# Two-layer evaluation of 1024 rows: the first range of the last data for eight tiles at once, held-back products, an early pass moved to the end, and pairs of tiles on one semaphore

**Profiler page.** The page is one execution under the profiler, slowest core; times in us unless marked ns, Lnnn a source line. Parts: engine busy times, 40 slices in busy tenths (PEclk is TensorE's granted clock), DMA queues, the critical chain, the costliest instruction groups (busy, mean ns, idle before and its releaser), DMA issues.

```text
span 109.9 us, 2652 instructions
## 1 busy us (share of the span) xinstructions
PE 52.0 (47%) x1236; PEld 43.7 (40%) x1236; DVE 93.9 (85%) x65; ACT 13.8 (13%) x18; POOL 7.2 (7%) x12
## 2 busy tenths in 40 slices
PE   0087000000069967000029995502989705998771
PEld 0085000000069956000029994401646305988550
DVE  0269949899898957989899999999999999999941
ACT  4269993000000000000000000100000000001000
POOL 8900000000000000000000000020000000001020
PEclk9999999999999999755555599975599985589999
DMA  4999999999999999999999999999999999999500
GB/s 66 382 417 473 417 425 455 388 462 425 417 455 388 461 425 410 453 388 421 425 429 425 412 425 408 425 435 417 412 412 412 412 412 402 396 398 381 192 1 1
DMA packets 6458, 42.20 MB, mean 384 GB/s; under 512 B 784, under 2 KB 2320, under 8 KB 4144
## 3 DMA queue, kind: packets, MB, share of 16 engines
q1 hardware_dynamic: 6368, 41.95, 92.5%
q10 hardware_dynamic: 80, 0.10, 0.4%
HBM read 42.04 MB, written 0.00 MB: 383 GB/s over the span
## 4 chain that ended last, share of the span: by engine, by line
DMA 55%; PE 24%; DVE 12%; SPq 3%; issue 3%; ACT 0%
DMA raw<-wfts 45%; PE acc L372 11%; PE acc L362 11%; DMA raw<-bfts 10%; DVE raw L299 9%; SPq L205 3%; DVE raw L308 3%; SPq L203 1%; PE p_x L398 0%; PE p_l1w L354 0%; PE p_x L405 0%; DVE mixed L322 0%; ACT b_sums L259 0%; PE p_y L412 0%; DVE y_out L330 0%
## 5 line engine op out<-in xcount | busy, mean ns | idle before, releaser
L308 DVE STREAM_TRANSPOSE raw<-raw 128x2560 f32<-128x2560 f32 x16 | 44.6, 2824 | 6.1 <-DMA raw<-wfts 6.1
L299 DVE STREAM_TRANSPOSE raw<-raw 128x2560 f32<-128x2560 f32 (+6 forms) x36 | 45.2, 1325 | 0.2 <-DMA raw<-bfts 0.2
L362 PE MATMUL acc<-raw,w_diag 128*32 128x128 f32 x640 | 23.0, 314 | 37.5 <-DVE raw L308 34.8
L362 PEld LDWEIGHTS acc<-raw,w_diag 128*32 128x32 f32 x640 | 21.7, 129 | 38.7 <-issue 24.2
L372 PE MATMUL acc<-raw,w_diag 128*32 128x128 f32 (+3 forms) x528 | 23.3, 339 | 11.5 <-DVE raw L299 10.3
L372 PEld LDWEIGHTS acc<-raw,w_diag 128*32 128x32 f32 x528 | 17.1, 127 | 17.1 <-DVE raw L299 11.5
L254 ACT COPY w_diag<-w_cols 32x640 f32<-32x640 f32 x8 | 10.4, 1344 | 1.1 <-DVE w_cols L277 1.1
L257 ACT COPY w_sums<-acc 128x256 f32<-128x256 f32 x1 | 0.4, 372 | 53.4 <-PE acc L362 53.4
L228 POOL TENSOR_TENSOR mixed<-w_sums,mix 128x256 f32<-128x256 f32 x1 | 0.7, 728 | 65.7 <-ACT w_sums L257 65.7
L272 DVE COPY to_all<-small 32x128 f32<-32x128 f32 x1 | 0.7, 710 | 4.9 <-DMA small<-params 4.9
L224 POOL MEMSET w_diag<- 128x5120 f32 x1 | 4.4, 4354 | 0.0
(11 more groups left out here) (46 smaller groups left out, 14.6 us busy)
## 6 DMA issues: line engine op xcount, KB each, us to landing
raw<-wfts SPq DMA_DIRECT2D x7, 2560.0 KB, 30.9
raw<-bfts SPq DMA_DIRECT2D x9, 1280.0 KB, 20.8
raw<-bfts SPq DMA_DIRECT2D x6, 640.0 KB, 15.1
raw<-wfts SPq DMA_DIRECT2D x2, 1280.0 KB, 7.5
raw<-bfts SPq DMA_DIRECT2D x4, 480.0 KB, 17.4
raw<-bfts SPq DMA_DIRECT2D x4, 320.0 KB, 15.0
raw<-bfts SPq DMA_DIRECT2D x4, 240.0 KB, 12.2
raw<-bfts SPq DMA_DIRECT2D x4, 160.0 KB, 9.3
```

What stands on the lines that cost most here:

```text
L299: return nc.vector.transpose(part, part)
L308: nc.vector.transpose(part, part).then_inc(rows_turned, 1)
L362: done = nc.tensor.matmul(acc[0][j * Q:(j + 1) * Q, group * HALF_T * Q:(group + 1) * HALF_T * Q], w_diag[:, b].rearrange("p q s o -> p (q ...
```

**Old kernel.**

- time, median of 3 runs: 111.49 us (111.42 to 111.89)
- the profiled execution: 111.68 us, span in the trace 109.9 us
- VectorE busy: 93.9 us (85%)
- TensorE busy: 52.0 us (47%)
- DMA queue of the loads: 41.95 MB, 92.5% of the span
- transposes of bfts (line 299): 45.2 us, idle before them 0.2 us

**Task.**

```python
# wfts, bfts: (1024, 5120) f32; stm: (1024, 1); ft_w: (4, 5120); l1_w: (8, 8); l2_w: (1, 8)
w = einsum('bf,of->bo', wfts, ft_w) + ft_b
b = einsum('bf,of->bo', bfts, ft_w) + ft_b
acc  = stm * concat([w, b], 1) + (1 - stm) * concat([b, w], 1)
l1_x = clip(acc, 0, 1)
l2_x = clip(einsum('bi,oi->bo', l1_x, l1_w) + l1_b, 0, 1)
y    = einsum('bi,oi->bo', l2_x, l2_w) + l2_b        # (1024, 1)
```

**Modification.** It makes five alterations. (1) The first range (blocks 0 to 29) of the second half is multiplied for all eight tiles in one step, behind the four pieces of tiles 4 to 7, and no longer once for tiles 0 to 3 and once for tiles 4 to 7; the `SPREAD` steps ahead of it hold only blocks 30 to 79 of tiles 0 to 3. (2) The last 32 blocks of the first half (`KEPT`) are held back in four parts of eight blocks, each behind a count of turned pieces; the part multiplied ahead for six tiles shrinks from 24 to 16 blocks. (3) The early pass starts a step later, works on 32 partitions with 128 columns in single matmuls, and its last product and store stand behind the last range. (4) The w side of the sums of tiles 4 to 7 and the early pass's bias go ahead of the steps. (5) In the last range (5 blocks) two loads share a semaphore, and one transpose turns two tiles.

```diff
+LAST = len(PIECES) - HALF_T
+FIRST_BLOCKS = RANGES[0][1]
+KEPT = ((1, 48, 8), (3, 56, 8), (4, 64, 8), (5, 72, 8))
+SPREAD = ((30, 10), (40, 10), (50, 10), (60, 10), (70, 10))
 STEPS = (*((FIRST_PIECES - 1 + i, first, blocks, 0, HALF_T) for i, (first, blocks) in enumerate(SPREAD)),
-         *((FIRST_PIECES + (i + 1) * HALF_T, first, blocks, HALF_T, HALF_T)
-           for i, (first, blocks) in enumerate(RANGES)))
-FIRST_DONE = len(SPREAD) - 1
-X1_FIRST, X2_FIRST, Y_FIRST = range(FIRST_DONE + 2, FIRST_DONE + 5)
-AHEAD_B, AHEAD_T = 24, 6
+         (FIRST_PIECES + HALF_T, 0, FIRST_BLOCKS, 0, TILES),
+         *((FIRST_PIECES + (i + 2) * HALF_T, first, blocks, HALF_T, HALF_T)
+           for i, (first, blocks) in enumerate(RANGES[1:])))
+FIRST_DONE = len(SPREAD)
+X1_FIRST, X2_FIRST = FIRST_DONE + 2, FIRST_DONE + 4
+AHEAD_B, AHEAD_T = 16, 6
...
-        x1_raw = sb("x1_raw", [P, GN])
-        x2_raw = sb("x2_raw", [P, GN])
-        y_raw = sb("y_raw", [PAIRS, GN])
-        x1 = [sb(f"x1_{h}", [P, GN]) for h in range(2)]
-        x2 = [sb(f"x2_{h}", [P, GN]) for h in range(2)]
-        y_out = [sb(f"y_out{h}", [PAIRS, GN]) for h in range(2)]
+        x1_raw = sb("x1_raw", [Q, N // 2])
+        x2_raw = sb("x2_raw", [Q, N // 2])
+        y_raw = sb("y_raw", [NQ, N // 2])
+        x1 = [sb("x1_0", [Q, N // 2]), sb("x1_1", [P, GN])]
+        x2 = [sb("x2_0", [Q, N // 2]), sb("x2_1", [P, GN])]
+        y_out = [sb("y_out0", [NQ, N // 2]), sb("y_out1", [PAIRS, GN])]
...
-        tail_loaded = [sem(f"tail_loaded{k}") for k in range(len(PIECES))]
+        tail_loaded = [sem(f"tail_loaded{k}") for k in range(LAST)]
+        pair_loaded = [sem(f"pair_loaded{k}") for k in range(HALF_T // 2)]
...
+        first_out = out.rearrange("(h t q r) o -> h q t (r o)", h=2, q=NQ, r=Q)[0]
...
-                sp.dma_start(raw[1][:, tile, first * Q:(first + blocks) * Q],
-                             feats[1][:, tile, HALF_F + first * Q:HALF_F + (first + blocks) * Q]
-                             ).then_inc(tail_loaded[i], 16)
+                load = sp.dma_start(raw[1][:, tile, first * Q:(first + blocks) * Q],
+                                    feats[1][:, tile, HALF_F + first * Q:HALF_F + (first + blocks) * Q])
+                if i < LAST:
+                    load.then_inc(tail_loaded[i], 16)
+                else:
+                    load.then_inc(pair_loaded[(i - LAST) // 2], 16)
...
-            for i, piece in enumerate(PIECES):
+            for i, piece in enumerate(PIECES[:LAST]):
                 dve.wait_ge(tail_loaded[i], 16)
                 turn(1, *piece).then_inc(tail_turned, 1)
+            for k in range(HALF_T // 2):
+                first, blocks, tile = PIECES[LAST + 2 * k]
+                part = raw[1][:, tile:tile + 2, first * Q:(first + blocks) * Q]
+                dve.wait_ge(pair_loaded[k], 32)
+                nc.vector.transpose(part, part).then_inc(tail_turned, 2)
...
+            def add_groups_first(side):
+                return nc.tensor.matmul(p_x1[0][0:Q, 0:N // 2], cols[:, C_SEL:C_SEL + Q], mixed[side][:, 0:N // 2],
+                                        start=side == 0, stop=side == 1)
+            def layer1_first():
+                return nc.tensor.matmul(p_x2[0][0:Q, 0:N // 2], l1_diag[0:Q, 0:NQ].rearrange("p q h -> p (q h)"),
+                                        x1[0][:], start=False, stop=True)
+            def layer2_first():
+                return nc.tensor.matmul(p_y[0][0:NQ, 0:N // 2], l2_diag[0:Q, 0:NQ], x2[0][:], start=True, stop=True)
+            def add_groups(side):
+                for g in range(GROUPS):
+                    t = HALF_T + g
+                    last = nc.tensor.matmul(p_x1[1][g * Q:(g + 1) * Q, 0:GN], cols[:, C_SEL:C_SEL + Q],
+                                            mixed[side][:, t * Q:(t + 1) * Q], start=side == 0, stop=side == 1)
+                return last
...
-            multiply(0, HALF_B // 2, HALF_B // 2).then_inc(unit_done, 1)
...
+            multiply(0, HALF_B // 2, KEPT[0][1] - HALF_B // 2)
+            for pieces, first, blocks in KEPT:
+                pe.wait_ge(tail_turned, pieces)
+                multiply(0, first, blocks)
+            pe.wait_ge(cols_ready, 1)
+            pe.wait_ge(w_mixed, 1)
+            add_groups(0)
+            pe.wait_ge(l1_ready, 1)
+            add_l1_bias_first()
...
             for i, (pieces, *part) in enumerate(STEPS):
                 if i == X1_FIRST:
-                    pe.wait_ge(w_mixed, 1)
                     pe.wait_ge(first_mixed, 1)
-                    pe.wait_ge(cols_ready, 1)
-                    pe.wait_ge(mix_ready, 2)
-                    add_groups(0, 0, start=True)
-                    add_groups(0, 1, stop=True).then_inc(x1_first_sum, 1)
-                    add_groups(1, 0, start=True)
-                    pe.wait_ge(l1_ready, 1)
-                    add_l1_bias(0)
+                    add_groups_first(0)
+                    add_groups_first(1).then_inc(x1_first_sum, 1)
                 if i == X2_FIRST:
                     pe.wait_ge(x1_first_ready, 1)
-                    layer1(0).then_inc(x2_first_sum, 1)
-                if i == Y_FIRST:
-                    pe.wait_ge(l2_ready, 1)
-                    pe.wait_ge(x2_first_ready, 1)
-                    layer2(0).then_inc(y_first_sum, 1)
+                    layer1_first().then_inc(x2_first_sum, 1)
                 if i == FIRST_DONE + 1:
 
                     pe.wait_ge(first_copied, 1)
...
             last.then_inc(b_summed, 1)
             pe.wait_ge(b_mixed, 1)
-            add_groups(1, 1, stop=True).then_inc(x1_sum, 1)
+            add_groups(1).then_inc(x1_sum, 1)
+            pe.wait_ge(l2_ready, 1)
+            pe.wait_ge(x2_first_ready, 1)
+            layer2_first().then_inc(y_first_sum, 1)
             pe.wait_ge(x1_ready, 1)
-            layer1(1).then_inc(x2_sum, 1)
+            layer1().then_inc(x2_sum, 1)
             pe.wait_ge(x2_ready, 1)
-            layer2(1).then_inc(y_sum, 1)
+            nc.tensor.matmul(p_y[1][0:PAIRS, 0:GN], l2_diag[:], x2[1][:], start=True, stop=True).then_inc(y_sum, 1)
```

More of the change, by code:

```diff
@@ L34 @@
 FIRST_PIECES = 2 * HALF_T - 1
-SPREAD = ((0, 20), (20, 20), (40, 20), (60, 10), (70, 10))
+LAST = len(PIECES) - HALF_T
+FIRST_BLOCKS = RANGES[0][1]
+KEPT = ((1, 48, 8), (3, 56, 8), (4, 64, 8), (5, 72, 8))
+SPREAD = ((30, 10), (40, 10), (50, 10), (60, 10), (70, 10))
 STEPS = (*((FIRST_PIECES - 1 + i, first, blocks, 0, HALF_T) for i, (first, blocks) in enumerate(SPREAD)),
-         *((FIRST_PIECES + (i + 1) * HALF_T, first, blocks, HALF_T, HALF_T)
-           for i, (first, blocks) in enumerate(RANGES)))
-FIRST_DONE = len(SPREAD) - 1
-X1_FIRST, X2_FIRST, Y_FIRST = range(FIRST_DONE + 2, FIRST_DONE + 5)
-AHEAD_B, AHEAD_T = 24, 6
+         (FIRST_PIECES + HALF_T, 0, FIRST_BLOCKS, 0, TILES),
[4 more added lines that the diff above has]
+AHEAD_B, AHEAD_T = 16, 6
 W_SPLIT = 8
@@ L237, in _ @@
             pool.wait_ge(y_first_copied, 1)
-            nc.gpsimd.tensor_scalar(y_out[0][:], y_raw[:], cols[0:PAIRS, C_L2B:C_L2B + 1], None,
+            nc.gpsimd.tensor_scalar(y_out[0][:], y_raw[:], cols[0:NQ, C_L2B:C_L2B + 1], None,
                                     ALU.add).then_inc(y_first_ready, 1)
@@ L260, in _ @@
             act.wait_ge(x1_first_sum, 1)
-            nc.scalar.copy(x1_raw[:], p_x1[0][:, 0:GN]).then_inc(x1_first_copied, 1)
+            nc.scalar.copy(x1_raw[:], p_x1[0][0:Q, 0:N // 2]).then_inc(x1_first_copied, 1)
             act.wait_ge(x2_first_sum, 1)
-            nc.scalar.copy(x2_raw[:], p_x2[0][:, 0:GN]).then_inc(x2_first_copied, 1)
+            nc.scalar.copy(x2_raw[:], p_x2[0][0:Q, 0:N // 2]).then_inc(x2_first_copied, 1)
             act.wait_ge(y_first_sum, 1)
-            nc.scalar.copy(y_raw[:], p_y[0][0:PAIRS, 0:GN]).then_inc(y_first_copied, 1)
+            nc.scalar.copy(y_raw[:], p_y[0][0:NQ, 0:N // 2]).then_inc(y_first_copied, 1)
             act.wait_ge(y_first_ready, 1)
-            act.dma_start(halves[0], y_out[0][:]).then_inc(first_stored, 16)
+            act.dma_start(first_out, y_out[0][:].rearrange("q (t r) -> q t r", r=Q)).then_inc(first_stored, 16)
         @block.vector
@@ L351, in _, with add_l1_bias_first @@
                                  start=True, stop=False)
[L353 to L357, removed]
+            def add_l1_bias_first():
+                nc.tensor.matmul(p_x2[0][0:Q, 0:N // 2], l1b_all[:, 0:NQ].rearrange("k a m -> k (a m)"),
+                                 one_row[:, 0:N // 2], start=True, stop=False)
+            nc.tensor.matmul(p_x2[1][:, 0:GN], l1b_all[:].rearrange("k a m -> k (a m)"), one_row[:, 0:GN],
+                             start=True, stop=False)
             def multiply_rows(group, half):
@@ L377, in multiply, with layer1 @@
                 return done
+            def add_groups_first(side):
[12 more added lines that the diff above has]
+                return last
+            def layer1():
+                for g in range(GROUPS):
```

(6 more changed lines are left out.)

**Effect.** Change in run time: +0.27%.

The changed kernel takes 111.9 us (median of 7 runs, 111.7 to 111.95) against 111.5 us before; the ratio is 1.0027, with a 95% interval of 1.0015 to 1.0039. The profiled execution took 111.83 us with a span of 110.1 us, where the one before had 111.68 and 109.9 us. Two of the six runs of one experiment (the held-back products alone, 113.95 us each) were more than 1.5% above that kernel's fastest and are left out of its median and ratio.

The account below looks back on a forecast made before the run. VectorE and TensorE race to the end, with TensorE late: 0.7 us gained from the lag, 0.2 from paired transposes, 0.1 to 0.2 lost to the early pass, sum -0.75 us, giving 110.75 us, between 110.2 and 111.6.

Parts of the forecast that it names:

- the lag: Before the final chain, whose first operation starts 0.96 us after VectorE's last transpose and waits for TensorE; the change can take this.
- the gain that was to outweigh such costs: Behind the last transpose: 0.2 us remain in place of 0.96, a gain of about 0.7 us.
- That TensorE was late and would catch up: SPREAD steps: fewer records and a clock kept up by held-back products; TensorE then waits for VectorE at each step.
- The strongest way to a slower kernel that was named: Clock at half through the eight-tile step and behind it: 112.4 us, about 1 us later; slower by over 0.5% at 0.13.
- that step was priced at 2.1 us: Eight-tile step of 60 records, 256 columns wide: about 2.1 us instead of 1.25, at 28 records per us.
- That 0.2 us remain behind the last transpose: TensorE behind VectorE's last transpose: only 10 records, 0.2 us, remain in place of 0.96.
- That the pairs save 0.2 us: VectorE's last range: paired transposes turn 1.0 us into about 0.8 us, a gain of 0.2 us.
- That the early pass costs 0.1 to 0.2 us by its last product and its store: Final chain: the early pass's last product stands in it, its store leaves shortly before the last; 0.1 to 0.2 us lost.

**Why the prediction was wrong: the lag could shrink by 0.24 us only, and two new costs took more than that.**

The main cause of the measured outcome, 111.9 us against 111.5, is a pair of small delays at the end that the change brings in: VectorE pauses for 0.34 us between the last two transposes, and the first layer of the early pass (the small layers of tiles 0 to 3) stands in front of TensorE's last step. With both taken out, and all the rest of the change kept, the kernel took 111.55 us, ratio 1.0003 (0.9994 to 1.0012). With only one of them taken out part of the loss stayed each time: 111.84, 111.76 and 111.68 us in three kernels that avoid the pause in three ways, 111.83 us with the first layer moved one step earlier. Their ratios are 1.0014 to 1.0025, with all four intervals above 1: whichever delay was left still held the last step. And the gain that was to outweigh such costs, 0.7 us, was 0.24 us in the traces.

**That TensorE was late and would catch up: right in the changed kernel, but not by the clock alone.** The forecast was that the held-back products (blocks of the first half, multiplied between the first pieces of the second) keep TensorE's clock up, and that it then waits for VectorE at each step. In the kernel before the clock fell to 0.50 at 90 us, after TensorE had stood idle from 87.4 us on; in the changed kernel it was 1.00 at 92 to 93 us, and TensorE idled in front of its steps. In the run with both delays out the clock was 0.50 from 90 to 92 us in spite of the held-back products, and TensorE still waited for VectorE at 95.44 us. Each of these is one profiled execution. Over all runs on one chip, 19 of 35 of the kernel before had a mean granted clock of 0.868 or less, and 7 of 44 of four variants with held-back products; on the other chip it was 2 of 17 with them and 2 of 17 without. So that they keep the clock up is suggested by one chip and not by the other; it is not shown. And a full clock was not enough: with the held-back products alone added to the kernel before, the clock was 1.00 and the final chain began 1.91 us behind the last transpose, not 0.2.

The strongest way to a slower kernel that was named, a clock at half through the eight-tile step, is not what happened. But that step was priced at 2.1 us, at 28 records per us, and took 3.65 us for its 60 records at full clock: 8 of those 28 had begun before their microsecond. By luck the room sufficed: TensorE still stood idle for 0.16 us in front of its last step but one.

**That 0.2 us remain behind the last transpose: wrong, and the largest term.** The sum priced the last 10 records at 48 per us, and nothing for their start. That rate is itself too high: of the 48 records in a microsecond at full clock 12 had begun before it. And in the traces a step that starts from idle takes 0.62 us for 10 records, 0.85 for 20 and 1.30 for 40: about 0.023 us per record and 0.39 us more for each start. So a last step of 10 records puts the final chain about 0.7 us behind the last transpose: it was 0.72 in the changed kernel, against 0.96 before. Between these two traces the term was worth 0.24 us, not 0.7.

**That the pairs save 0.2 us: wrong sign.** The forecast was 0.8 us for four tiles in place of 1.0. The two-tile form comes near it: with an increment of 1 in place of 2 the two last transposes took 0.86 us together and left no gap, where the four single ones of the kernel before took 0.98. But the change lets each add 2 to the counter that TensorE waits for, and in both traces with that increment VectorE paused, 0.34 and 0.32 us, before the next one, although the last load had landed 0.50 us before the late start in the first of them; the last transpose ended at 105.44 us, 0.33 later than in the kernel before. The two-tile transpose ahead of the pause, which follows one that adds 1, started without a gap. The shared semaphore is not the cause: with it kept and single transposes there was no gap. How the increment by 2 makes the pause is not shown.

**That the early pass costs 0.1 to 0.2 us by its last product and its store: wrong in place, near in size by luck.** Moving the product out of the chain and issuing the store 0.67 us ahead of the last one left the time at 111.83 us, with the pairs kept. What costs is its first layer, two records in front of the last step. With single transposes the last one ended at 104.90 us and the step began at 105.15; with that layer one step earlier the chain started 0.72 us behind the last transpose in place of 0.92. The sum had no term for that layer.

**How much there was to win.** The profiled execution of the kernel before, with its lag of 0.96 us, took 111.68 us, above the median of 111.5. Of 35 runs of that kernel on one chip, the 19 with a mean granted clock up to 0.868 had a median of 111.66 us and the 16 with 0.876 or more one of 111.47 us; the profiled one had 0.86. On the other chip the two runs at 0.868 or less took 111.72 and 111.75 us, and the other fifteen had a median of 111.49 us. So the lag in the page was likely larger than the usual one. With both delays out the final chain began 1.38 us behind the last load's landing, against 1.62 in the kernel before, and yet the median, 111.55 us, was no lower. A smaller usual lag would explain that; so would a cost elsewhere in the change. No trace of the kernel before at the higher clock was taken, so this stays open.

**What the smaller number of records may be for.** In the kernel before, with the held-back products added alone, the granted clock was 1.00, and the time rose to 112.60 us, ratio 1.0118 (1.0067 to 1.017). TensorE stopped twice, for 1.29 and 1.75 us, and the trace has a packet of 16 KB of an instruction queue at 95.70 to 96.79 us, in front of the first stop, and one at 101.84 to 102.81 us, into the second. The two stops lie 256 TensorE instructions apart: 253 matmul and weight-load records and three waits. The kernel before has its pause of 0.76 us at the same count of TensorE instructions as the second stop, but in front of the 10th matmul record of a step of 40, where the kernel with the held-back products stops in front of the 26th; so in these two traces the place goes by the count and not by the work. The changed kernel, with 452 matmul records behind 70 us in place of 512, had no such stop there. That TensorE outran the loading of its own instructions is the reading these rows suggest; no run tested it by itself. The Trainium skill, "Runtime: NRT & Kernel Launch", section "Instruction fetch mechanics", says that instructions are refilled in 16 KiB blocks of 256 and that crossing a block is mostly hidden. The block size and the distance of the stops agree with this trace; if the stops are such crossings, their 1.29 and 1.75 us were not hidden.

**What to carry to other kernels.**

Price the last short step by a step of the same kind that starts from idle, not by the rate of a long run: the start alone was 0.39 us here, more than the 0.23 us of the ten records. When two engines end almost together, look at what each of them still has in front of its last instruction, because removing one small delay shows little while the other stands: 111.9 became 111.68 to 111.84 with one out, and 111.55 with both. Before a rate is taken from a count of records in a stretch, see how many of them began before it: 48 were 36 here. Read one profiled execution beside the spread of the times before taking its idle time for the usual one.

**What the runs showed of the hardware that was not expected.**

A VectorE transpose that increments a semaphore by 2 was followed by a pause of 0.34 and 0.32 us in two traces; with an increment of 1, and only the count that TensorE waits for changed with it, the next transpose started without a gap.

TensorE at full clock stopped for 1.29 and 1.75 us, behind and during packets of 16 KB of an instruction queue, at places 256 of its instructions apart. In the first stop the loads had the DMA engines fully busy (a share of 1.06 at 97 to 98 us), in the second not (0.44 at 103 to 104 us). The kernel with these stops took 1.2% longer.
